# Plain fp32 matmuls for all dense products, and causal masks of all maxima tiles on TensorE

## The chip, the cores and the metric

One core of one Trainium2 chip runs the whole kernel. The metric is the device time in microseconds. TensorE does matmuls into eight PSUM banks of 512 fp32 columns; VectorE, ScalarE and GpSimd read and write tiles in SBUF and PSUM; SyncE issues most of the DMAs.

## The reference

The input x is (4, 1024, 256) in fp32. It is normalised over its last dimension, then an attention and a feed-forward network run on it side by side, and their results are combined:

```python
xn = layernorm(x)
# attention, 16 heads of 16 features
Q, K, V = xn @ Wq.T, xn @ Wk.T, xn @ Wv.T
scores = rope(Q) @ rope(K).T / 4
scores = where(causal, finfo.min, scores)
s = (softmax(scores) @ V) @ Wo.T
# feed-forward, 1024 inner features; fwht is a Walsh-Hadamard transform
h = fwht(xn * SU_ug) / 64
up, gate = h @ W_up.T * (Wscale_up * 64), h @ W_gate.T * (Wscale_gate * 64)
y = fwht(silu(gate) * up * SU_dp) / 64 @ W_down.T * (Wscale_dp * 64)
out = x + s * silu(y)
```

## The kernel before

The tokens are cut into eight chunks of 512. Activations lie transposed, features on the partitions and the 512 tokens of a chunk along the columns.

first_block folds the Hadamard transforms into the feed-forward weights (fold_weights, lines 708, 709 and 715, with plain fp32 operands), and then goes through the eight chunks: it normalises x, transposes it, forms Q and K (features, line 667) and V (values, line 681), rotates Q and K, and stores them in DRAM. The feed-forward jobs of the first chunks are put between (early_jobs): 'gate' and 'up' jobs (ffn_features, line 343) and 'down' jobs in quarters (ffn_down, line 353).

second_block runs the attention in 16 units (batch by group of four heads) and, beside it, the other feed-forward jobs and the output projection ('piece', line 1454). It is one list of rounds, five for each unit, the same on every engine. In a round TensorE does four tiles of maxima for the next unit (max_tile, line 1368), two steps of scores for the present one (scores, line 1391) and two of weighing (weigh, line 1413), and the round's jobs (jobs_at), one or two. Banks are handed out by a planner at build time (give, before_of); TensorE waits for the former holder of a bank in wait_banks.

A dense product in fp32 is done in three fp32r matmuls. Each operand has a high part (a copy rounded to fp32r) and a low part (the operand less the high part); the products high by high, high by low and low by high are added up in PSUM. The parts are made by:

- ScalarE: take_xh, kinds_high (which stays), weights_high, hidden_high (on GpSimd in the rounds, line 1254), high_part, end_high;
- VectorE: take_xl, weights_low, weights_rest, low_part, end_low;
- GpSimd: hidden_low (line 411), low_part, and one low part at the end (line 1328).

The exact maxima of the scores are found ahead of the exponentials. A unit has 20 tiles of maxima (TILES): 128 queries by up to 512 keys, of one or both pairs of heads, for the two row groups e = 0 and 1, which lie in two banks. Where a tile has both pairs (2w <= 512 columns; four tiles per unit lie on the diagonal so), TensorE adds the causal mask with four small bf16 matmuls (line 1379), and VectorE takes plain maxima of both banks (line 1686). The eight diagonal tiles of one pair get their mask from VectorE: tensor_tensor_reduce adds the triangle `tri` and takes the maximum, one bank at a time (line 1681).

SyncE, GpSimd and ScalarE work off their own lists in program order, so a waiting instruction holds all behind it. GpSimd's list in a round holds the cuts of the probabilities (cut_ahead, line 1249), hidden, hidden_low and the scaling of the heads. At the end (after the last round) come end_piece (line 1470), piece for the last chunk in two halves, divide, gate_last and the last stores.

Of the kernel before, what the change touches and what calls it, by code (L numbers as in the profile page):

```python
# [4 lines left out]
F32 = mybir.dt.float32  # L5
# [6 lines left out]
P = 128  # L12
# [22 lines left out]
LOWEST = -3e+38  # L35
# [84 lines left out]
for m, what in enumerate(sequence):  # L120
# [8 lines left out]
    for b in early_banks[turn]:  # L129
# [19 lines left out]
CHAIN = [{'load': -3, 'recip': -2, 'keep': -1, 'spread': 0, 'scale': 1, 'high': 2, 'low': 2, 'more': 3, 'piece': 5,  # L149
          'sum': 5, 'out': 6},  # L150
         {'load': 5, 'recip': 6, 'keep': 7, 'spread': 8, 'scale': 9, 'high': 10, 'low': 10, 'more': 11, 'piece': 12,
# [7 lines left out]
for what, later in (('load', -2), ('recip', -1), ('keep', -1), ('spread', 0), ('scale', 1), ('high', 2), ('low', 2)):  # L159
    chain_at[END + later, what] = LAST - 1  # L160
for what, later in (('load', 1), ('recip', 1), ('keep', 2), ('spread', 2), ('scale', 2), ('high', 3), ('low', 3)):
    chain_at[END + later, what] = LAST
# [117 lines left out]
HID_AT = 16512  # L280
WUG_AT = 69248
# [4 lines left out]
class Shared:  # L286

    def __init__(self, nc, ctx):
# [4 lines left out]
        self.hid_hi = nc.alloc_sbuf_tensor_at('hid_hi', [P, IB, CH], F32R, offset=HID_AT)  # L293
        self.hid_lo = nc.alloc_sbuf_tensor_at('hid_lo', [P, IB, CH], F32R, offset=HID_AT + 4 * IB * CH)
        self.ident = sb('ident', [P, P])
        self.tri = sb('tri', [P, CH])
# [4 lines left out]
        self.wug_hi = sb('wug_hi', [P, DC, 2 * INTER], F32R)  # L301
        self.wug_lo = sb('wug_lo', [P, DC, 2 * INTER], F32R)

        self.late = nc.alloc_sbuf_tensor_at('late', [P, 5 * DC, CH], F32, offset=WUG_AT)
        self.wd_hi = sb('wd_hi', [P, IB, D], F32R)
        self.wd_lo = sb('wd_lo', [P, IB, D], F32R)
        self.xh = sb('xh1', [P, DC, CH], F32R)
        self.xl = sb('xl1', [P, DC, CH], F32R)
# [13 lines left out]
        self.hid_ok, self.hh_ok, self.hl_ok, self.down_ok = (sem('hid_ok'), sem('hh_ok'), sem('hl_ok'), sem('down_ok'))  # L322
# [15 lines left out]
def ffn_features(pe, ps, sh, bank, ib, first_col, done):  # L338
    cols = slice(first_col + ib * P, first_col + (ib + 1) * P)
    terms = [(w, a, d) for d in range(DC)  # L340
             for w, a in ((sh.wug_hi, sh.xh), (sh.wug_hi, sh.xl), (sh.wug_lo, sh.xh))]
    for m, (w, a, d) in enumerate(terms):
        last = pe.matmul(ps[:, bank, :], w[:, d, cols], a[:, d, :], start=m == 0, stop=m == len(terms) - 1)  # L343
    last.then_inc(done, 1)


def ffn_down(pe, ps, sh, bank, n, o, q):
    per = IB // QUARTERS
    pe.wait_ge(sh.hl_ok, nth_hid(n, per * (q + 1)))
# [8 lines left out]
def gate_tanh(act, ps, sh, bank, n, ib):  # L358
    m = nth_hid(n, ib)
    act.wait_ge(sh.gate_ok, m + 1)  # L360
    if m >= NA:
        act.wait_ge(sh.hl_ok, m - NA + 1)
# [31 lines left out]
def hidden(pool, sh, n, ib):  # L394
# [7 lines left out]
def wait_hidden(eng, sh, n, ib):  # L402
    eng.wait_ge(sh.hid_ok, nth_hid(n, ib) + 1)
    if n:
        eng.wait_ge(sh.down_ok, nth_down(n - 1, DC - 1, ib // 2) + 1)


def hidden_low(pool, sh, n, ib):
    m = nth_hid(n, ib)
    pool.wait_ge(sh.hh_ok, m + 1)  # L410
    pool.tensor_tensor(sh.hid_lo[:, ib, :], sh.a_sb[:, m % NA, :], sh.hid_hi[:, ib, :].bitcast(F32),  # L411
                       op=ALU.subtract).then_inc(sh.hl_ok, 1)
# [7 lines left out]
def first_block(nc, ps, io, scr, sh):  # L420
# [4 lines left out]
    with ctx:  # L425
# [14 lines left out]
        wqkv_hi = sb('wqkv_hi', [P, DC, 3 * D], F32R)  # L440
# [1448 lines left out]
```

## Time and profile before

| | us |
|---|---|
| median of three runs | 804.27 |
| lowest and highest | 802.99, 805.40 |
| profiled execution, span | 804.6 |
| TensorE busy | 787.2 (98%) |
| VectorE busy | 566.7 (70%) |
| ScalarE busy | 497.8 (62%) |
| GpSimd busy | 411.1 (51%) |

The profile is of one execution. A matmul's start is recorded and its end is modelled, so that matmuls that follow each other overlap in the records: the duration of one is longer than the step from its start to the next start. "PE" is TensorE's matmuls, "PEld" its weight loads, which run beside them. The first block takes the first 212 us of the span.

### The profile page before, as it was taken

The page shows a single profiled execution, that of the slowest core. Times are in us where ns is not written, and L with a number is a line of the kernel's source. Part 1 is how long each engine was busy: PE and PEld are TensorE (multiplying, and loading weights), DVE is VectorE, ACT ScalarE, POOL GpSimd, SP SyncE. Part 2 cuts the span into 40 slices and gives each one's busy share as a digit, 9 for nine tenths or more (in the row PEclk, how much of TensorE's full clock was granted, in tenths as well). Part 3 has the DMA queues.
Part 4 walks back from the last instruction along what each step waited for, and adds up shares of the span by engine and source line. Part 5 has one row for each costly group of instructions (what it writes and reads, how often), then busy time and mean ns, then how long its engine had stood idle before and what let it go on. Part 6 is the DMA issues. An engine that isn't in the chain of part 4 may idle for free. (4 is left out here: it accounts for less than half of the span.)

```text
span 804.6 us, 14554 instructions
## 1 busy us (share of the span) xinstructions
PE 787.2 (98%) x5232; PEld 482.7 (60%) x5232; DVE 566.7 (70%) x1021; ACT 497.8 (62%) x686; POOL 411.1 (51%) x472
## 2 busy tenths in 40 slices
PE   8999999999999999999999999999999999999987
PEld 4678788888766555555555555555555555555545
DVE  5875545456686777777777777777777777777736
ACT  4576355463544777667777665677766677666472
POOL 3878678574742463321765434267453236746233
PEclk9999999999999999999999999999999999999997
DMA  9262444354541222333333453334344333445121
GB/s 319 84 199 96 158 156 158 106 131 145 182 113 39 65 77 60 91 107 107 103 107 110 122 171 93 95 108 132 115 114 142 98 105 95 133 130 170 67 87 70
DMA packets 61248, 95.71 MB, mean 119 GB/s; under 512 B 10553, under 2 KB 27641, under 8 KB 61177
## 3 DMA queue, kind: packets, MB, share of 16 engines
q1 hardware_dynamic: 59176, 92.42, 38.0%
q10 hardware_dynamic: 2000, 2.36, 0.9%
q8 instruction: 42, 0.69, 0.4%
q14 instruction: 30, 0.24, 0.1%
HBM read 57.54 MB, written 36.95 MB: 117 GB/s over the span
## 5 line engine op out<-in xcount | busy, mean ns | idle before, releaser
L1564 ACT ACTIVATE probs<-ps 128x1024 f32<-128x1024 f32 (+1 forms) x320 | 292.0, 938 | 93.7 <-PE ps L1391 92.0
L1686 DVE TENSOR_REDUCE mx<-ps 128x4 f32<-128x1024 f32 (+1 forms) x192 | 216.1, 1134 | 58.9 <-PE ps L1368 37.2
L1249 POOL TENSOR_SCALAR_AFFINE_SELECT probs<-probs 128x256 f32<-128x256 f32 (+1 forms) x192 | 92.6, 485 | 255.1 <-ACT probs L1564 254.5
L1681 DVE CUSTOM_DVE_ANT_0 ps<-ps,tri 128x512 f32<-128x512 f32 (+1 forms) x256 | 153.8, 652 | 48.4 <-PE ps L1368 48.3
L1413 PE MATMUL ps<-probs,v_ones 128*32 128x512 f32 (+3 forms) x1584 | 157.0, 486 | 0.1
L1391 PE MATMUL ps<-q_s,k_s 64*128 64x512 f32 (+3 forms) x768 | 143.7, 399 | 3.8 <-ACT probs L1564 1.4
L1368 PE MATMUL ps<-k_s,q_s 48*128 48x512 f32 (+3 forms) x768 | 134.7, 381 | 4.1 <-DVE mx L1686 0.8
L1391 PEld LDWEIGHTS ps<-q_s,k_s 64*128 64x128 f32 x768 | 67.0, 184 | 103.9 <-issue 53.6
L1368 PEld LDWEIGHTS ps<-k_s,q_s 48*128 48x128 f32 x768 | 69.5, 185 | 63.6 <-ACT probs L1564 38.2
L343 PE MATMUL ps<-xh,wug_hi 128*128 128x512 f32 x256 | 105.6, 413 | 1.0 <-DVE rot L898 1.0
L398 POOL TENSOR_TENSOR a_sb<-a_sb,u_sb 128x512 f32<-128x512 f32 x64 | 82.4, 1295 | 41.7 <-ACT u_sb L371 20.9
L343 PE MATMUL ps<-xl,wug_hi 128*128 128x512 f32 x256 | 100.1, 391 | 0.0
L343 PE MATMUL ps<-xh,wug_lo 128*128 128x512 f32 x256 | 100.1, 391 | 0.0
L411 POOL TENSOR_TENSOR hid_lo<-a_sb,hid_hi 128x512 fp32r<-128x512 f32 x64 | 83.4, 1314 | 3.5 <-ACT hid_hi L828 3.1
L384 DVE SCALAR_TENSOR_TENSOR a_sb<-a_sb,ps 128x512 f32<-128x512 f32 x64 | 43.7, 684 | 47.6 <-ACT a_sb L363 47.6
L363 ACT ACTIVATE a_sb<-ps,half_gate 128x512 f32<-128x512 f32 x64 | 44.1, 688 | 46.5 <-PE ps L343 35.6
L371 ACT ACTIVATE u_sb<-ps,half_both 128x512 f32<-128x512 f32 x64 | 44.0, 687 | 37.0 <-PE ps L343 35.7
L1413 PEld LDWEIGHTS ps<-probs,v_ones 128*32 128x32 f32 x1584 | 35.4, 108 | 45.1 <-issue 36.9
L343 PEld LDWEIGHTS ps<-xh,wug_hi 128*128 128x128 f32 x256 | 48.0, 187 | 23.6 <-issue 13.7
L353 PE MATMUL ps<-hid_hi,wd_hi 128*128 128x512 f32 x128 | 54.1, 423 | 0.6 <-POOL hid_lo L411 0.4
L343 PEld LDWEIGHTS ps<-xh,wug_lo 128*128 128x128 f32 x256 | 48.1, 188 | 10.7
L343 PEld LDWEIGHTS ps<-xl,wug_hi 128*128 128x128 f32 x256 | 48.2, 188 | 8.3
(151 smaller groups left out, 1061.5 us busy)
## 6 DMA issues: line engine op xcount, KB each, us to landing
scr_qk<-kinds SPq DMA_DIRECT2D x64, 256.0 KB, 2.4
q_s<-scr_qk SPq DMA_DIRECT2D x64, 128.0 KB, 2.8
k_s<-scr_qk SPq DMA_DIRECT2D x64, 128.0 KB, 3.0
scr_heads<-o_raw SPq DMA_DIRECT2D x30, 256.0 KB, 2.1
scr_v<-v_st SPq DMA_DIRECT2D x16, 256.0 KB, 2.9
q_s<-scr_qk SPq DMA_DIRECT2D x64, 64.0 KB, 3.0
k_s<-scr_qk SPq DMA_DIRECT2D x64, 64.0 KB, 3.1
v_raw<-scr_v SPq DMA_DIRECT2D x16, 256.0 KB, 2.8
```

Of the source, the lines that this page charges most:

```text
L343: last = pe.matmul(ps[:, bank, :], w[:, d, cols], a[:, d, :], start=m == 0, stop=m == len(terms) - 1)
L353: last = pe.matmul(ps[:, bank, :], w[:, ib, cols], h[:, ib, :], start=ib == 0 and k == 0, stop=ib == IB - 1 and k == 2)
L363: act.activation(sh.a_sb[:, m % NA, :], ps[:, bank, :], ACT.Tanh, scale=sh.half_gate[:, ib:ib + 1]).then_inc(sh.t_ok, 1)
L398: pool.tensor_tensor(sh.a_sb[:, m % NA, :], sh.a_sb[:, m % NA, :], sh.u_sb[:, m % NUP, :], op=ALU.mult).then_inc(sh.hid_ok, 1)
L411: pool.tensor_tensor(sh.hid_lo[:, ib, :], sh.a_sb[:, m % NA, :], sh.hid_hi[:, ib, :].bitcast(F32), op=ALU.subtract).then_inc(sh.hl_ok, 1)
L1249: pool.affine_select(out=part, in_=part, compare_op=ALU.is_ge, fill=0.0, base=0, pattern=pattern, channel_multiplier=-1).then_inc(cut, 1)
L1368: last = pe.matmul(ps[:, banks[e], n * w:(n + 1) * w], q[rows, i // TPC, p, i % TPC * P:(i % TPC + 1) * P], keys[rows, part, p, 0:w], star ...
L1391: last = pe.matmul(ps[:, banks[e], col:col + w], k_s[u % 2][rows, j // TPC, p, j % TPC * P:(j % TPC + 1) * P], q_s[u % 2][rows, c, p, q0:C ...
L1413: last = pe.matmul(ps[VW * h:VW * (h + 1), bank, lo:queries.stop], v_ones[u % 2][:, j, h, :], probs[:, nth_step(u, s) % 2, h // 2, h % 2, ...
L1564: act.activation(probs[:, n % 2, p, :, 0:w], ps[:, bank:bank + 2, 0:w], ACT.Exp, scale=SCALE).then_inc(exp_ok, 1)
L1681: last = dve.tensor_tensor_reduce(part_of, part_of, sh.tri[:, CH - w:CH], 1.0, LOWEST, ALU.add, ALU.max, mx[:, v % 2, kind, h, i % TPC:i % ...
L1686: last = dve.tensor_reduce(out[:, :, pairs[0]:pairs[0] + n], ps[:, banks[0]:banks[0] + 2, 0:n * w].rearrange('p e (x k) -> p e x k', x=n), ...
```

## The change

All dense products are done by one plain fp32 matmul each; high and low parts and the semaphores between them go. Only the parts of Q and K for the scores (kinds) stay. hidden writes its product straight to `hid` and waits for the down jobs of the chunk before; load_more puts x into a tile of its own, and waits for the sums of the chunk before. In max_tile every diagonal tile is masked by TensorE, and read_tile is one plain maximum of both banks.

```diff
 def ffn_features(pe, ps, sh, bank, ib, first_col, done):
     cols = slice(first_col + ib * P, first_col + (ib + 1) * P)
-    terms = [(w, a, d) for d in range(DC)
-             for w, a in ((sh.wug_hi, sh.xh), (sh.wug_hi, sh.xl), (sh.wug_lo, sh.xh))]
-    for m, (w, a, d) in enumerate(terms):
-        last = pe.matmul(ps[:, bank, :], w[:, d, cols], a[:, d, :], start=m == 0, stop=m == len(terms) - 1)
+    for d in range(DC):
+        last = pe.matmul(ps[:, bank, :], sh.wug[:, d, cols], sh.xt[:, d, :], start=d == 0, stop=d == DC - 1)
     last.then_inc(done, 1)
...
     for ib in range(per * q, per * (q + 1)):
-        for k, (w, h) in enumerate(((sh.wd_hi, sh.hid_hi), (sh.wd_hi, sh.hid_lo), (sh.wd_lo, sh.hid_hi))):
-            last = pe.matmul(ps[:, bank, :], w[:, ib, cols], h[:, ib, :], start=ib == 0 and k == 0,
-                             stop=ib == IB - 1 and k == 2)
+        last = pe.matmul(ps[:, bank, :], sh.wd[:, ib, cols], sh.hid[:, ib, :], start=ib == 0, stop=ib == IB - 1)
...
     pool.wait_ge(sh.u_ok, m + 1)
-    pool.tensor_tensor(sh.a_sb[:, m % NA, :], sh.a_sb[:, m % NA, :], sh.u_sb[:, m % NUP, :],
+    if n:
+        pool.wait_ge(sh.down_ok, nth_down(n - 1, DC - 1, ib // (IB // QUARTERS)) + 1)
+    pool.tensor_tensor(sh.hid[:, ib, :], sh.a_sb[:, m % NA, :], sh.u_sb[:, m % NUP, :],
                        op=ALU.mult).then_inc(sh.hid_ok, 1)
...
-def hidden_low(pool, sh, n, ib):
...
                 for o in range(DC):
                     cols = slice((2 * which + o) * P, (2 * which + o + 1) * P)
-                    terms = [(w, a, d) for d in range(DC)
-                             for w, a in ((wqkv_hi, xh[par]), (wqkv_hi, xl[par]), (wqkv_lo, xh[par]))]
...
+                    for d in range(DC):
+                        last = pe.matmul(ps[:, bank + o, :], wqkv[:, d, cols], xt[par][:, d, :], start=d == 0,
+                                         stop=d == DC - 1)
...
                 eng.wait_ge(scaled, ch + 1)
-                eng.wait_ge(low, ch + 1)
+                if ch:
+                    eng.wait_ge(res_ok, DC * ch)
...
-                masked = len(pairs) == 2
+                masked = part == i // TPC
...
                             cols = slice(SLOT * (e + 1 - late), SLOT * (e + 1 - late) + P)
-                            out = ps[:, banks[e], 0:2 * w].rearrange('p (x k) -> p x k', x=2)[:, :, w - P:w]
-                            rhs = sh.mask[rows, cols].rearrange('p (one k) -> p one k', one=1).to_broadcast([SLOT, 2, P])
+                            n = len(pairs)
+                            out = ps[:, banks[e], 0:n * w].rearrange('p (x k) -> p x k', x=n)[:, :, w - P:w]
+                            rhs = sh.mask[rows, cols].rearrange('p (one k) -> p one k', one=1).to_broadcast([SLOT, n, P])
                             last = pe.matmul(out, sh.one_hot[rows, cols], rhs, start=False, stop=late == 1)
...
-                if part == i // TPC and len(pairs) == 1:
-                    for e in range(2):
-                        h = NPAIR * e + pairs[0]
-                        part_of = ps[:, banks[e], 0:w]
-                        last = dve.tensor_tensor_reduce(part_of, part_of, sh.tri[:, CH - w:CH], 1.0, LOWEST,
-                                                        ALU.add, ALU.max, mx[:, v % 2, kind, h, i % TPC:i % TPC + 1])
-                else:
-                    n = len(pairs)
...
-                last.then_inc(tile_read, 1)
+                n = len(pairs)
+                out = mx[:, v % 2, kind, :, i % TPC].rearrange('p (e x) -> p e x', e=2)
+                dve.tensor_reduce(out[:, :, pairs[0]:pairs[0] + n],
+                                  ps[:, banks[0]:banks[0] + 2, 0:n * w].rearrange('p e (x k) -> p e x k', x=n),
+                                  axis=AX.X, op=ALU.max).then_inc(tile_read, 1)
```

The values (line 681), the pieces (line 1454) and the last pieces (line 1470) are changed in the same way as the features.

## Rows read from the trace of the kernel before

**Rows 1.** The page's part 1: busy us, share of the span, instructions

```profile
PE 787.2 (98%) x5232; PEld 482.7 (60%) x5232; DVE 566.7 (70%) x1021; ACT 497.8 (62%) x686; POOL 411.1 (51%) x472
```

**Rows 2.** Stages: span, then busy us (instructions) of PE, PEld, DVE, ACT, POOL; clock, DMA

```profile
100.00:120.00 20.00, 20.00 (x101) 16.95 (x100) 8.50 (x10) 12.36 (x21) 14.89 (x13) 1.00 0.47 158
...
500.00:600.00 100.00, 99.29 (x751) 53.48 (x749) 77.38 (x148) 70.49 (x95) 50.88 (x66) 1.00 0.39 109
```

**Rows 3.** TensorE's waits: line, releaser, us in total, times, longest us

```profile
PE ps L1391 <- ACT probs L1564: 1.4, 4, 0.5
...
PE ps L353 <- POOL hid_lo L411: 0.4, 1, 0.4
```

**Rows 4.** Records of the lines 708 and 715: count, duration min/median/max, first and last start

```profile
L708 PE MATMUL ps<-raw,had x16: 590/592/667, 8.4 to 28.1; 128*128 128x512 f32 x16
...
L715 PE MATMUL ps<-raw,had x8: 590/592/592, 37.9 to 48.5; 128*128 128x512 f32 x8
```

**Rows 5.** Weight loads in order of time, 8 to 13 us: start, duration, line

```profile
8.86 0.19 PEld L709 LDWEIGHTS ps<-raw,had 128*128 128x128 f32 x1 [0.24 <-issue]
...
11.43 0.14 PEld L653 LDWEIGHTS ps<-ident,x_sb 128*128 128x128 f32 x1 [0.24 <-issue]
```

**Rows 6.** All engines in order of time, 40 to 50 us: first and last of each run

```profile
43.84 0.40 PE L343 MATMUL ps<-xh,wug_hi 128*128 128x512 f32 x1
...
47.02 0.39 PE L343 MATMUL ps<-xh,wug_lo 128*128 128x512 f32 x1
...
49.20 0.19 PEld L681 LDWEIGHTS ps<-wqkv_hi,xh 128*128 128x128 f32 x1
...
49.54 0.19 PEld L681 LDWEIGHTS ps<-wqkv_hi,xh 128*128 128x128 f32 x1
```

**Rows 7.** TensorE by line and shape: one of three terms of each dense product

```profile
L343 PE MATMUL ps<-xh,wug_hi 128*128 128x512 f32 x256 | 105.6, 413 | 1.0 <-DVE rot L898 1.0
...
L353 PE MATMUL ps<-hid_hi,wd_hi 128*128 128x512 f32 x128 | 54.1, 423 | 0.6 <-POOL hid_lo L411 0.4
...
L667 PE MATMUL ps<-xh,wqkv_hi 128*128 128x512 f32 x64 | 25.4, 396 | 0.0
...
L681 PE MATMUL ps<-wqkv_hi,xh 128*128 128x256 f32 x64 | 19.0, 297 | 0.0
...
L1454 PE MATMUL ps<-o_hi,wo_hi 128*128 128x512 f32 x26 | 10.9, 420 | 0.8 <-DVE mx L1681 0.8
```

**Rows 8.** In order of time, 400.6 to 401.9 us: a masked tile and the load behind

```profile
400.86 0.12 PEld L1379 LDWEIGHTS ps<-mask,one_hot 64*128 64x128 bf16 x4
...
400.99 0.20 PEld L1391 LDWEIGHTS ps<-q_s,k_s 64*128 64x128 f32 x2
```

**Rows 9.** VectorE by line and shape: masked and plain maxima

```profile
L1686 DVE TENSOR_REDUCE mx<-ps 128x2 f32<-128x1024 f32 x128 | 155.1, 1223 | 37.2 <-PE ps L1368 37.2
L1681 DVE CUSTOM_DVE_ANT_0 ps<-ps,tri 128x512 f32<-128x512 f32 x128 | 85.5, 719 | 31.5 <-PE ps L1368 31.4
```

**Rows 10.** GpSimd by line and shape: the low parts of the hidden units

```profile
L411 POOL TENSOR_TENSOR hid_lo<-a_sb,hid_hi 128x512 fp32r<-128x512 f32 x64 | 83.4, 1314 | 3.5 <-ACT hid_hi L828 3.1
```

**Rows 11.** Waits of TensorE's weight loads, as in rows 3

```profile
PEld ps L1368 <- ACT probs L1564: 38.2, 57, 0.8
...
PEld ps L1391 <- ACT probs L1564: 19.6, 30, 0.9
```

**Rows 12.** In order of time, 402.3 to 405.1 us: maxima, scores, maxima

```profile
402.42 0.50 PE L1368 MATMUL ps<-k_s,q_s 48*128 48x512 f32 x2
...
402.75 0.40 PE L1391 MATMUL ps<-q_s,k_s 64*128 64x512 f32 x2
...
402.99 0.41 PE L1368 MATMUL ps<-k_s,q_s 48*128 48x512 f32 x2
```

**Rows 13.** In order of time, 778 to 805 us: before the last products

```profile
795.53 0.72 POOL L1328 TENSOR_TENSOR q_s<-o_raw,q_s 128x256 fp32r<-128x256 f32 x1 [0.71 <-ACT q_s L1616]
...
796.40 0.42 PE L1470 MATMUL ps<-q_s,end_hi 128*128 128x256 f32 x1 [0.90 <-POOL q_s L1328]
```

More of the change, by code:

```diff
@@ L157 @@
             chain_at[round_of(NG * (b + 1), 2) + later, what] = QC * b + c
-for what, later in (('load', -2), ('recip', -1), ('keep', -1), ('spread', 0), ('scale', 1), ('high', 2), ('low', 2)):
+for what, later in (('load', -2), ('recip', -1), ('keep', -1), ('spread', 0), ('scale', 1)):
     chain_at[END + later, what] = LAST - 1
-for what, later in (('load', 1), ('recip', 1), ('keep', 2), ('spread', 2), ('scale', 2), ('high', 3), ('low', 3)):
+for what, later in (('load', 1), ('recip', 1), ('keep', 2), ('spread', 2), ('scale', 2)):
     chain_at[END + later, what] = LAST
@@ L677, in values @@
                         tok = slice((2 * n + t) * P, (2 * n + t + 1) * P)
-                        terms = [(a, w, d) for d in range(DC)
-                                 for a, w in ((xh[par], wqkv_hi), (xh[par], wqkv_lo), (xl[par], wqkv_hi))]
-                        for m, (a, w, d) in enumerate(terms):
-                            last = pe.matmul(ps[:, bank + n, t * D:(t + 1) * D], a[:, d, tok], w[:, d, 2 * D:],
-                                             start=m == 0, stop=m == len(terms) - 1)
+                        for d in range(DC):
+                            last = pe.matmul(ps[:, bank + n, t * D:(t + 1) * D], xt[par][:, d, tok], wqkv[:, d, 2 * D:],
+                                             start=d == 0, stop=d == DC - 1)
                     last.then_inc(v_ok, 1)
@@ L1269, in scale_heads @@
                 last.then_inc(scaled, 1)
-            def low_part(ch):
-                pool.wait_ge(high, ch + 1)
-                pool.wait_ge(scaled, ch + 1)
-                for rows, o in parts_of(ch):
-                    last = pool.tensor_tensor(low_of(ch)[rows, o], heads_of(ch)[rows, o],
-                                              high_of(ch)[rows, o].bitcast(F32), op=ALU.subtract)
-                last.then_inc(low, 1)
             def add_x(ch, o):
@@ L1316, in _ @@
                     take_values(v)
-                if at(z, 'low') is not None and at(z, 'low') < LAST - 1:
-                    low_part(at(z, 'low'))
                 if at(z, 'scale') is not None and at(z, 'scale') < LAST:
@@ L1443, in piece @@
                     pe.wait_ge(o_taken, QC * (NU - 1) + m + 1)
-                pe.wait_ge(high, ch + 1)
-                pe.wait_ge(low, ch + 1)
+                if ch == LAST:
+                    pe.wait_ge(last_scaled, 1)
+                else:
+                    pe.wait_ge(scaled, ch + 1)
                 if ch == 0:
-                    pe.wait_ge(wo_ok, 1)
+                    pe.wait_ge(wo_in, 16)
                 cols = slice(o * P, (o + 1) * P)
                 whole = groups_of(ch) == NG
-                terms = [(w, a, d) for d in range(DC)
-                         for w, a in ((wo_hi, high_of(ch)), (wo_lo, high_of(ch)), (wo_hi, low_of(ch)))]
-                for n, (w, a, d) in enumerate(terms):
+                for d in range(DC):
                     rows = slice(0, rows_of(ch, d))
-                    last = pe.matmul(ps[:, bank_of[turn], queries], w[rows, d, cols], a[rows, d, queries], start=n == 0,
-                                     stop=whole and n == len(terms) - 1)
+                    last = pe.matmul(ps[:, bank_of[turn], queries], wo[rows, d, cols], heads_of(ch)[rows, d, queries],
+                                     start=d == 0, stop=whole and d == DC - 1)
                 if whole:
@@ L1467, in end_piece @@
                 cols = slice(o * P, (o + 1) * P)
-                terms = ((end_hi, fin_hi), (end_lo, fin_hi), (end_hi, fin_lo))
-                for n, (w, a) in enumerate(terms):
-                    last = pe.matmul(ps[:, end_bank(m, o), queries], w[:, cols], a[:, c, queries], start=False,
-                                     stop=n == len(terms) - 1)
-                last.then_inc(piece_ok, 1)
+                pe.matmul(ps[:, end_bank(m, o), queries], wo_end[:, cols], o_raw[c][:, queries], start=False,
+                          stop=True).then_inc(piece_ok, 1)
             def sums_to_rows(m):
@@ L1641, in _ @@
                     take_heads(u - 1, 1)
-                if at(z, 'high') is not None and at(z, 'high') < LAST - 1:
-                    high_part(at(z, 'high'))
                 if z < NR:
                     normalise_at(z)
-                if z < NR:
-                    for j in ups(z - 1):
-                        hidden_high(*j[1:])
                 if now:
@@ L1828, in _ @@
             divide(2)
-            end_low(2)
             for m in (1, 2):
```

277 lines of the change are left out of this document (56 added, 221 removed).

## Prediction

> **What bounds the kernel now.** The page's busy shares come first: TensorE 98%, with VectorE, ScalarE and GpSimd at 70, 62 and 51% [rows 1]. A share of 98% is not yet a bound, because a matmul's modelled end lies well behind the moment at which the next one starts. So the second view is the table of stages: in the first block (100 to 120 us) and in the attention rounds (500 to 600 us) TensorE has hardly a gap, at a granted clock of 1.00, while VectorE, ScalarE and GpSimd idle for a quarter to a half of the time [rows 2]. The third is TensorE's list of waits: its longest entry is 1.4 us in total, and what the change is partly about, the hidden units' low part on GpSimd, has held it up for 0.4 us in the whole run [rows 3]. The kernel is bound by what TensorE has to stream, nearly everywhere. The price of the change is therefore TensorE's steps from start to start, not the durations of the instructions and not the other engines' savings.
>
> **The dense products.** Each is now three fp32r matmuls (high by high, high by low, low by high) and becomes one plain fp32 matmul. The new form is already in the trace: the Hadamard folds are plain fp32. fold_weights calls line 708 eight times (four parts, two halves) and line 715 four times; the trace has 16 and 8 records of them [rows 4]. So one plain call is two records, a weight load and a matmul each. From the load at 8.86 us to the one at 11.43 us there are six steps at 128x512, 0.428 us each [rows 5]; a call is 2 x 0.428 = 0.857 us. The fp32r form: between 43.84 and 47.02 us lie fourteen steps of line 343, 0.227 us each [rows 6]; three are 0.681 us. The plain product is dearer by 0.176 us, a quarter, not cheaper. Counted [rows 7], dividing the records of three terms by three: 256 products of line 343 (768 records), 128 of line 353, 64 of line 667, and 28 of line 1454 at full width (26 of full rows, 2 of half). That is 476 x 0.176 = +83.8 us. Line 681 has 64 products of 256 columns: three steps are 49.54 - 49.20 = 0.34 us [rows 6], the plain form is half of 0.857, 0.43 us: +5.8 us. The few half-width products at the end come to about +1 us. Sum: +90 us. These steps were taken where TensorE runs without a wait; the gaps between jobs (a switch between row-tiled and full matmuls) stay as they are. Bounds: if a part of the extra above 0.213 us per fp32r step is not gone with the form but moves to the gaps, I take 8 us off or put 2 us on: +82 to +92.
>
> The Trainium skill (FP8 and Floating Point Precision, TensorE Precision Notes) says that a true fp32 product takes four passes through the array. That speaks against this change: 4 x 0.2133 us for 512 columns would be 0.853 us against three passes. By it the sum would be the same within 3 us; the two records of 0.428 us agree with it.
>
> **The masks.** Of the 20 tiles of maxima of a unit four (two pairs of heads each) get their causal mask from TensorE; the eight diagonal tiles of one pair get theirs on VectorE. Now TensorE adds it to all: 16 units x 8 tiles x 4 = 512 more small bf16 matmuls, in 128 groups of two steps, as two row groups run side by side. The trace shows them only at 256 columns: the first loads at 400.86 us, the load of the scores behind at 400.99, which is when the second step starts; a step is 0.12 to 0.13 us and the two 0.24 us [rows 8]. The new ones have 128 columns. Lower bound, the steps shrink with the columns: 0.12 us. Upper bound, they don't, since the 0.2 us load of the next fp32 weights [rows 8] can't hide behind a short mask: 0.24 us. I take 0.17, nearer the lower end, since the stream of the first step halves surely and only the load behind the second is laid bare: 128 x 0.17 = +22 us (15 to 31).
>
> On the weights of these masks the Trainium skill (TensorE: Matmul & The Clock Gate, Weight-path perf modes) says that non-fp32 weights of 128 columns load fast. That would put the first step at its lower bound; the sum would be 2 or 3 us lower.
>
> **What is taken away.** VectorE: in each tile two masked maxima of 0.72 us at 512 columns become one plain maximum of both banks, 1.22 us at two times 512 [rows 9]; over 128 tiles that is 128 x (1.44 - 1.22) = 28 us less work at least. GpSimd loses 83.4 us on line 411 alone [rows 10], ScalarE the casts of the high parts, VectorE the low parts of x and of the weights. All this lies beside TensorE, and as TensorE gets slower the cover gets better. Worth of it on the path: the loads of lines 1368 and 1391 often come late behind ScalarE's exponentials (57 and 30 times, 38.2 and 19.6 us of the load path's idle time) [rows 11], and some behind VectorE. Those idle times lie mostly under a running matmul; what is laid bare is about the length by which a late load outlasts it, some 0.1 us each: from the maxima at 402.42 us to the scores at 402.75 it is 0.33 us, from these to the next maxima at 402.99 only 0.24 [rows 12]. Twice the 87 events named, to cover VectorE's, would be 17 us. The exponentials themselves don't get shorter, only the dense jobs between them longer and the banks of the masked tiles free 0.2 us sooner. I take 4 us off (0 to 17).
>
> **Start and end.** At the start TensorE works on the folds while the high and low parts are made, so nothing is gained. At the end the last chain runs through a high part on ScalarE, a low part on GpSimd of 0.72 us and then the first of the last products at 796.40 us [rows 13]; with the copies gone this is about 1.5 us shorter, and the plain products behind it are dearer by as much. Taken as -1 us.
>
> **Moved waits.** GpSimd's hidden now waits for the products of the chunk before, ahead of writing; the cuts of the probabilities are queued behind it. By the order of jobs all of a chunk's downs are issued before the next chunk's gates, so it finds the wait met. SyncE's load_more waits for the sums of the previous chunk, which lie rounds before it; the stores queued behind aren't touched. Both cost nothing as long as this order holds; if GpSimd did stop there, the weighing step would be late next.
>
> **Sum**, against the profiled execution: 804.6 + 90 + 22 - 4 - 1 = 911.6 us; the median of the three runs, 804.27, is 0.3 us below it. I write 911.
>
> **Rivals.**
> - Faster: a plain product costs one record, 0.43 us, if the second record of the folds were an artefact of the trace or if the compiler split only those. Then 476 x (0.428 - 0.681) = -120 us, line 681's 64 x (0.214 - 0.34) = -8, masks and the rest +17: about 693 us. It decides for faster as soon as a plain product is below 0.681 - 17/476 = 0.645 us. Against it: the start of what follows the two records moves with both of them, so the array is held for both. Chance 0.03.
> - The others' relief is worth its full 17 us and the masks only 15: 804.6 + 87 + 15 - 17 - 1 = 889 us. For it: so many loads end behind ScalarE and VectorE. Against: ScalarE's exponentials, which it waits for, are untouched. Chance 0.14.
> - The masks cost more than their steps: VectorE gets each diagonal tile later by the mask, and TensorE, which comes back to the bank pair, waits again for the length of a mask, 0.15 us a tile: 804.6 + 92 + 31 + 19 = 947 us at the most. For it: VectorE is at 77% in the rounds [rows 2]. Against: it loses 28 us of work just there. Chance 0.08.
> - My forecast, a TensorE that stays the bound and pays its steps: chance 0.75.
>
> **Numbers.** The range takes in the bounds of the dense products, masks and relief without all of them falling together: 893 to 925 us. A measurement of this kernel can't tell less than about 0.3% from no change. Slower by more than that: 0.96; faster 0.03, all from the first rival; within it 0.01.
>
> **What would show it.** In the changed profile: lines 343, 353, 667 and 681 with two records for each product at steps of 0.43 us (0.21 for 681); TensorE still at 98%, and GpSimd down by over 80 us, VectorE by over 28, on a longer span; the first block, with 224 of the products and all of line 681, longer by some 45 us, the rounds by some 62; 128 more groups of masks, with the instruction behind each starting 0.12 to 0.24 us later. It is wrong if the records of the dense lines step by 0.21 us, if TensorE's waits add up to tens of microseconds, or if the granted clock leaves 1.00 in the rounds.

## Result and profile after

The changed kernel takes 894.58 us (median of 4 runs, 893.22 to 894.7) against 804.12 us (4 runs of the kernel before on the same chip): a ratio of 1.112, 95% interval 1.110 to 1.113. That is 90 us slower where 107 had been forecast, near the low edge of the range. The profiled execution spans 893.0 us; a span is some 1.7 us shorter than the device time of the same execution (894.7 us here). One execution in experiment 7 (1422 us) and one in experiment 10 (1455 us) ran far longer than the others of their kernel, for a reason that isn't known, and no ratio here uses them.

From the page of the changed kernel, the busy line [rows 1], the granted clock of TensorE in 40 slices, and three groups of instructions:

```profile
PE 880.6 (99%) x5190; PEld 404.1 (45%) x5190; DVE 516.9 (58%) x591; ACT 472.3 (53%) x642; POOL 289.1 (32%) x366
...
PEclk9999999999999999999999999999999999999999
...
L331 PE MATMUL ps<-xt,wug 128*128 128x512 f32 x512 | 235.0, 602 | 0.0
...
L340 PE MATMUL ps<-hid,wd 128*128 128x512 f32 x256 | 119.1, 605 | 0.0
...
L386 POOL TENSOR_TENSOR hid<-a_sb,u_sb 128x512 f32<-128x512 f32 x64 | 82.3, 1288 | 101.9 <-ACT u_sb L357 41.4
```

Line 331 (343 before) has 512 records for its 256 products, line 340 (353 before) 256 for its 128: two records a product, with no exception. TensorE has fewer matmuls and is busy longer; the three other engines have given up 9 to 19 points of their shares, and the kernel is slower all the same. The same two stages of the changed kernel as in [rows 2], same columns:

```profile
100.00:120.00 20.00, 20.00 (x61) 10.71 (x60) 7.49 (x16) 6.10 (x9) 6.25 (x6) 1.00 0.16 59
500.00:600.00 100.00, 99.80 (x750) 44.52 (x752) 65.80 (x68) 60.72 (x81) 26.93 (x43) 1.00 0.38 114
```

and the longest of TensorE's own waits, against [rows 3] (for whom, total us, times, longest):

```profile
PE ps L1268 <- DMA q_s<-shift: 2.0, 2, 1.0
PE ps L1268 <- ACT probs L1434: 1.3, 3, 0.5
PE ps L1268 <- DVE mx L1524: 1.0, 5, 0.2
```

TensorE has hardly a gap, the other engines idle for a third to three quarters of the rounds, and none of its waits adds up to more than 2 us. The weight loads of the plain products, from the timeline of the changed kernel (start, duration, engine, line):

```profile
439.83 0.19 PEld L331 LDWEIGHTS ps<-xt,wug 128*128 128x128 f32 x1 [0.24 <-issue]
440.26 0.19 PEld L331 LDWEIGHTS ps<-xt,wug 128*128 128x128 f32 x1 [0.24 <-issue]
```

One every 0.43 us, the step of the folds in [rows 5].

**Where the 90 us are.** The starts of three instructions cut both traces into stages: the first matmul of maxima (line 1368, 1244 after) at 212.0 us before and 253.2 after; the last weighing at 791.3 and 881.7; the last end piece at 800.6 and 889.0. So the first block is longer by 41 us, the rounds (579.3 to 628.5 us) by 49, and the end is shorter by 2. These 2 us are not the change's: the clock of TensorE in the profiled execution of the kernel before was at its lower level from 796.6 us on, as the last digit of its page shows,

```profile
PEclk9999999999999999999999999999999999999997
```

and in the profiles of experiments 1, 4, 6 and 7, which keep the three-term products at the end but have the full clock there, the same stretch takes 7.3 to 7.7 us, like the 7.3 of the changed kernel. For each line I add, record by record, the time from each start to the start of TensorE's next matmul:

```
                         before    after   more   forecast   per product, before / after
343 -> 331                184.5    227.9   43.4     45.1      0.721 / 0.890   (256 products)
353 -> 340                 95.7    114.5   18.8     22.5      0.748 / 0.895   (128)
667 -> 628                 44.6     54.9   10.3     11.3      0.697 / 0.858   (64)
681 -> 640                 23.7     27.6    3.9      5.8      0.370 / 0.431   (64, 256 columns)
1454 -> 1331               27.2     30.7    3.5      5.9      (with the half-width ones)
sum, dense                375.7    455.6   80       90.6
masks, 1379 -> 1256        14.2     35.2   21.0     22
maxima, 1368 -> 1244      103.4     93.6   -9.8
scores, 1391 -> 1268      109.7    107.5   -2.2     -4 for these three
weighing, 1413 -> 1290    148.0    147.3   -0.7
all else                   53.6     53.8    0.2     -1
span                      804.6    893.0   88.4
```

### The profile page after: what moved, and what is told of

It reads as the page before. It is cut to its first block, busy times and chain, and to the rows that moved or that the text cites. A ratio compares the mean times of both kernels' runs of the same rounds, so it can differ in the third digit from the quotient of the medians.

```text
span 893.0 us, 13806 instructions
## 1 busy us (share of the span) xinstructions
PE 880.6 (99%) x5190; PEld 404.1 (45%) x5190; DVE 516.9 (58%) x591; ACT 472.3 (53%) x642; POOL 289.1 (32%) x366
## 4 chain that ended last, share of the span: by engine, by line
PE 67%; DVE 1%; ACT 1%; issue 1%; DMA 1%; SPq 0%; DVEq 0%; ACTq 0%
PE ps L1290 15%; PE ps L331 15%; PE ps L1268 11%; PE ps L1244 9%; PE ps L340 8%; PE ps L1331 3%; PE ps L1256 3%; DVE mx L1524 1%; DMA q_s<-shift 1%; ACT probs L1434 1%; PE ps L1342 0%; ACT y_sb L364 0%; DVE y_sb L376 0%; PE ps L1303 0%; PE ps L1310 0%
## 5 line engine op out<-in xcount | busy, mean ns | idle before, releaser
L1524 DVE TENSOR_REDUCE mx<-ps 128x2 f32<-128x1024 f32 (+3 forms) x320 | 349.4, 1115 | 151.4 <-PE ps L1256 91.7
L331 PE MATMUL ps<-xt,wug 128*128 128x512 f32 x512 | 235.0, 602 | 0.0
L331 PEld LDWEIGHTS ps<-xt,wug 128*128 128x128 f32 x512 | 93.1, 190 | 108.1 <-issue 105.9
L340 PE MATMUL ps<-hid,wd 128*128 128x512 f32 x256 | 119.1, 605 | 0.0
L386 POOL TENSOR_TENSOR hid<-a_sb,u_sb 128x512 f32<-128x512 f32 x64 | 82.3, 1288 | 101.9 <-ACT u_sb L357 41.4
L340 PEld LDWEIGHTS ps<-hid,wd 128*128 128x128 f32 x256 | 46.1, 189 | 52.8 <-issue 50.9
L1256 PE MATMUL ps<-mask,one_hot 64*128 64x128 bf16 (+1 forms) x768 | 62.3, 240 | 0.0
L628 PE MATMUL ps<-xt,wqkv_raw 128*128 128x512 f32 x128 | 57.2, 592 | 0.0
L364 ACT ACTIVATE y_sb<-ps,half_down 128x512 f32<-128x512 f32 x16 | 11.0, 688 | 75.6 <-PE ps L340 75.6
L530 POOL TENSOR_TENSOR rot<-rot 128x512 f32<-128x512 f32 x16 | 20.3, 1267 | 67.9 <-DVE rot L837 67.9
```

What stands on the lines that cost most here:

```text
L331: last = pe.matmul(ps[:, bank, :], sh.wug[:, d, cols], sh.xt[:, d, :], start=d == 0, stop=d == DC - 1)
L340: last = pe.matmul(ps[:, bank, :], sh.wd[:, ib, cols], sh.hid[:, ib, :], start=ib == 0, stop=ib == IB - 1)
L386: pool.tensor_tensor(sh.hid[:, ib, :], sh.a_sb[:, m % NA, :], sh.u_sb[:, m % NUP, :], op=ALU.mult).then_inc(sh.hid_ok, 1)
L628: last = pe.matmul(ps[:, bank + o, :], wqkv[:, d, cols], xt[par][:, d, :], start=d == 0, stop=d == DC - 1)
L1256: last = pe.matmul(out, sh.one_hot[rows, cols], rhs, start=False, stop=late == 1)
L1524: dve.tensor_reduce(out[:, :, pairs[0]:pairs[0] + n], ps[:, banks[0]:banks[0] + 2, 0:n * w].rearrange('p e (x k) -> p e x k', x=n), axis=A ...
```

## The experiments

The forecast rested on one theory: TensorE is the bound, and what it streams more or less is paid in full. The rivals: the relief of the other engines is worth something, or the masks cost more than their steps. Ratios are against the kernel before on the same chip: 804.67 us in the first four experiments, 804.13 in the next four, 804.18 in the last two.

**1. The masks alone.** The kernel before, with the eight tiles' masks on TensorE and plain maxima, the dense products unchanged.

```
-                masked = len(pairs) == 2
+                masked = part == i // TPC
...
+                            n = len(pairs)
+                            out = ps[:, banks[e], 0:n * w].rearrange('p (x k) -> p x k', x=n)[:, :, w - P:w]
...
-                if part == i // TPC and len(pairs) == 1:
-                    (per head: dve.tensor_tensor_reduce(part_of, part_of, sh.tri[...], ...))
-                else: (dve.tensor_reduce over both banks)
+                (dve.tensor_reduce over both banks, for every tile)
```

> The kernel before with the second part of the change alone: TensorE masks all diagonal tiles, VectorE takes plain maxima; the dense products stay three fp32r matmuls. Theory S (TensorE's steps set the time, relief of VectorE is worth next to nothing, a mask costs about 0.1 us a tile because it hides part of a gap that was there anyway): 128 x 0.1 = +13 us, 817 us, ratio 1.016. Theory R (masks cost the 0.17 us of the prediction, +22 us, and some 10 us come back because the banks are read sooner): +12 us as well, so this run alone does not tell them apart, only together with the one in which nobody masks these tiles. Neither: under +5 us or over +25 us.

Measured: 814.2 us, 1.0117 (1.0100 to 1.0133), so +9.4 us, less than the 12 to 13 of either theory.

**2. The dense products alone.** The changed kernel, with the masks back where they were.

```
-                masked = part == i // TPC
+                masked = len(pairs) == 2
...
-                (dve.tensor_reduce over both banks, for every tile)
+                if part == i // TPC and len(pairs) == 1:
+                    (per head: dve.tensor_tensor_reduce(part_of, part_of, sh.tri[...], ...))
+                else: (dve.tensor_reduce over both banks)
```

> The changed kernel with the masks back on VectorE, so the dense products alone are changed. Theory S, from the steps of the changed trace: the dense lines take 81 us more from start to start than before, +78 to +83 us, 882 to 887 us, ratio 1.10. Theory R, by which the relief of ScalarE and GpSimd on the path is worth up to 17 us: about +70 us, 874 us. The step I predicted, 90 us of dense products with no relief: 894 us.

Measured: 880.63 us, 1.0943 (1.0921 to 1.0964), so +75.9 us (0.0943 x 804.6), between the two theories (+70 and +78 to 83). The two halves add up to 85, the whole change gives 90. The uncertainty of the three ratios together is about 2.5 us, so most of the 5 us between them is real: something is gained by either half and can be gained only once. Experiment 4 shows where.

**3. The changed kernel without the new masks,** plain maxima kept, so that only TensorE's mask steps differ. The eight tiles' masks are left out of the computation.

```
-                masked = part == i // TPC
+                masked = len(pairs) == 2
```

> The changed kernel with the eight diagonal tiles of one pair left unmasked by everybody (that part of the computation is left out: their maxima run over later keys too) and read by plain maxima. It gives the price of the new masks on TensorE. Theory S: 0.1 us a tile, 13 us below the changed kernel, 881 us. Theory R: 0.17 us a tile, 22 us below, 872 us.

Measured: 877.99 us, 1.0915 (1.0897 to 1.0933). The masks cost 1.1118 - 1.0915 = 0.0203 of 804, 16.3 us, or 0.127 us for each of the 128 tiles, between the two theories (13 and 22 us). Against experiment 2, the same TensorE work with the cheaper reading by VectorE, it is 2.6 us less, VectorE's relief in the kernel of plain products; the two intervals overlap, so this figure is hardly clear of noise.

**4. The same on the side of the kernel before:** its eight tiles unmasked (left out of the computation), plain maxima.

```
-                if part == i // TPC and len(pairs) == 1:
-                    (per head: dve.tensor_tensor_reduce)
-                else: (dve.tensor_reduce over both banks)
+                (dve.tensor_reduce over both banks, for every tile)
```

> The kernel before with the same eight tiles left unmasked (left out of the computation) and read by plain maxima: VectorE's relief without TensorE's masks. Theory S: TensorE's steps are the same, 802 to 804 us, ratio 0.997 to 1.000. Theory R: the banks free earlier are worth some 10 us, 794 us, ratio 0.988.

Measured: 798.47 us, 0.9927 (0.9912 to 0.9941). Experiment 1 less this one is the masks' price again: 15.7 us, 0.123 us a tile. And VectorE's relief is worth 5.9 us here, more than a theory of TensorE's steps alone allows and less than the full one. The first block is as long as before (212.0 and 211.9 us); 2.2 us of it come at the beginning of the rounds (first score of line 1391 at 253.0 us before, at 250.8 here), the rest later. A part of the 2.2 us is the clock. TensorE's matmuls in the kernel before:

```profile
238.41 0.50 PE L1368 MATMUL ps<-k_s,q_s 48*128 48x512 f32 x2 [0.77 <-DVE mx L1686]
239.45 0.44 PE L1368 MATMUL ps<-k_s,q_s 48*128 48x384 f32 x2 [0.54 <-DVE mx L1681]
...
242.69 0.63 PE L353 MATMUL ps<-hid_lo,wd_hi 128*128 128x512 f32 x1
243.12 0.61 PE L353 MATMUL ps<-hid_hi,wd_lo 128*128 128x512 f32 x1
243.55 0.42 PE L353 MATMUL ps<-hid_hi,wd_hi 128*128 128x512 f32 x1
243.80 0.40 PE L353 MATMUL ps<-hid_lo,wd_hi 128*128 128x512 f32 x1
```

TensorE waits 0.77 and 0.54 us for the maxima of lines 1686 and 1681, and from 240.2 to 243.6 us the same matmul steps by 0.43 us instead of 0.24: the lower level of its clock (1.2 GHz; the granted clock was 0.53 from 240 to 243 us), eight steps, some 1.6 us. Neither experiment 4 nor the changed kernel has such a stretch there. It isn't in every execution: the mean clock of the 17 executions of the kernel before that go with experiments 5 to 8 goes from 0.995 to 1.000, and experiment 6, with still longer masked maxima, has none there in its profile.

What both halves counted stands in the steps of the lines of maxima, scores and weighing. They are 361.1 us before, 5.5 less in experiment 4 (the relief of the masked maxima alone), 7.3 less in experiment 2 (the dense products alone) and 9.0 less in experiment 3, which has both. 5.5 + 7.3 - 9.0 = 3.8 us are in either half and come once only: most of the 5 us. Experiment 2 leaves the masked maxima on VectorE, so its 7.3 us come from the longer dense jobs between, or from the casts that ScalarE, VectorE and GpSimd no longer make; which of these was not tested apart.

**5. GpSimd's relief.** The changed kernel, where GpSimd computes each hidden product twice, the first time into a spare tile: it gets back the length of hidden_low, the largest part of what it had lost.

```
+    pool.tensor_tensor(sh.spare[:, m % 2, :], sh.a_sb[:, m % NA, :], sh.u_sb[:, m % NUP, :], op=ALU.mult)
     pool.tensor_tensor(sh.hid[:, ib, :], sh.a_sb[:, m % NA, :], sh.u_sb[:, m % NUP, :],
```

> The changed kernel with GpSimd doing each product of the hidden units twice (the first into a spare tile), which gives back 64 operations of 1.3 us, the load that the low parts were. Theory S: it all lies beside TensorE, 894 to 896 us, the same as the changed kernel. Theory R (relief of GpSimd counts): 900 us or more.

Measured: 893.31 us, 1.1116 (1.1102 to 1.1130), no different from the changed kernel's 1.1118. From its page, the busy line and the added group:

```profile
PE 879.5 (99%) x5190; PEld 403.8 (45%) x5190; DVE 519.8 (58%) x591; ACT 472.0 (53%) x642; POOL 371.5 (42%) x430
...
L387 POOL TENSOR_TENSOR spare<-a_sb,u_sb 128x512 f32<-128x512 f32 x64 | 81.3, 1270 | 71.9 <-issue 39.6
```

82 of the 122 us by which GpSimd had been relieved were worth nothing here. ScalarE's relief, 25 us of busy time (497.8 to 472.3), was not tested by itself.

**6. Masks all on VectorE.** The opposite of the change, and a candidate for a faster kernel: before, with the masks of the two-pair tiles too added by VectorE, head by head.

```
-                masked = len(pairs) == 2
+                masked = False
...
-                if part == i // TPC and len(pairs) == 1:
+                if part == i // TPC:
                     for e in range(2):
-                        (one masked maximum)
+                        for n, p in enumerate(pairs):
+                            (one masked maximum each)
```

> The change's second part the other way round, in the kernel before: VectorE masks the four two-pair tiles too, one head at a time, and TensorE masks nothing. TensorE loses 64 x 0.24 = 15 us of steps, VectorE gains about 64 x 1.2 = 75 us of work, in the rounds from 77% to about 88%. Theory S: what TensorE loses comes off, -10 to -15 us, 790 to 794 us. Rival B (VectorE's longer hold of the bank pair becomes a wait of TensorE of some 0.3 us a tile): 64 x 0.3 = 19 us back, 804 to 810 us.

Measured: 807.08 us, 1.0042 (1.0029 to 1.0055): slower. It rids TensorE of 64 groups of masks at 0.24 us [rows 8], which would be 15 us. The traces show less: from the last maxima matmul of such a tile to TensorE's next instruction that is no mask it is 21.4 us before in all 64 tiles, of which 7 lie ahead of the masks, and still 17.7 here without them, since the step from the last maxima matmul to another kind of matmul (0.28 us on average) is longer than the step to a mask (0.11 us). So the masks' going saves about 4 us, the kernel has lost 3 on balance, and VectorE's longer reading costs some 7 us, 0.1 us a tile (an estimate from these figures). TensorE's longest waits there:

```profile
PE ps L1392 <- DVE mx L1688: 3.5, 13, 0.4
PE ps L1368 <- DVE mx L1683: 2.5, 3, 1.4
PE ps L1392 <- DVE mx L1683: 2.1, 8, 0.4
```

They are all on VectorE's maxima now. With two smaller ones they add up to 8.8 us, against 2.3 before, which fits the 7 us. The time lies in the range of my rival, but not by its sum: both what it gave to the masks and what it took for the wait were more than twice too large.

**7. The narrowest of these only** (two pairs of 128 columns).

```
-                masked = len(pairs) == 2
+                masked = len(pairs) == 2 and w > P
...
-                if part == i // TPC and len(pairs) == 1:
+                if part == i // TPC and (len(pairs) == 1 or w == P):
                     (one masked maximum for each head, as in experiment 6)
```

> The same as the last run for the narrowest two-pair tiles alone (128 keys, two of a unit): 32 x 0.24 = 8 us less for TensorE, about 32 x 1.2 = 38 us more for VectorE. Theory S: -5 to -8 us, 796 to 799 us. Rival B: no gain, 803 us or more.

Measured: 804.23 us, 1.0002 (0.9993 to 1.0011). Give and take are equal. Of the three ways tried to move masks (experiments 1, 6 and 7) none gains.

**8. Does the theory hold downwards?** If TensorE's steps are paid in full when added, the third term of each gate and up product (wug_lo by xh, 256 matmuls at 0.227 us [rows 6], 58 us) should give 58 us when left out. This kernel computes the products without that term.

```
-             for w, a in ((sh.wug_hi, sh.xh), (sh.wug_hi, sh.xl), (sh.wug_lo, sh.xh))]
+             for w, a in ((sh.wug_hi, sh.xh), (sh.wug_hi, sh.xl))]
```

> The kernel before without the third term (low part of the weights by high part of x) of the gate and up products: 256 matmuls of 128x512 are left out of the computation. Theory S (TensorE is the bound, with room below): 256 x 0.227 = -58 us, 746 us, ratio 0.928. Rival B (the other engines are close behind, VectorE at 77% and ScalarE at 70% in the rounds): half of it or less comes through, 775 us or more.

Measured: 781.19 us, 0.9720 (0.9703 to 0.9737): 22.5 us of the 58. My theory fell there, and the rival stated beforehand holds. TensorE's longest waits, and the table of stages of this kernel (columns as in [rows 2]); the last row, set apart, is the kernel before in the first of these stretches:

```profile
PE ps L1368 <- DVE mx L1686: 6.5, 15, 0.8
PE ps L653 <- DVE rot L898: 4.8, 2, 2.4
PE ps L1368 <- DVE mx L1681: 4.6, 14, 0.8
```

```profile
50.00:100.00 50.00, 45.33 (x226) 37.41 (x226) 32.78 (x51) 27.60 (x44) 41.62 (x32) 1.00 0.38 127
100.00:150.00 50.00, 46.82 (x229) 39.23 (x228) 29.35 (x45) 27.74 (x45) 35.99 (x30) 0.97 0.41 137
...
120.00:125.00 5.00, 4.21 (x24) 4.12 (x23) 3.62 (x7) 3.67 (x6) 5.00 (x6) 0.66 0.10 36
500.00:600.00 100.00, 96.87 (x744) 50.21 (x742) 79.76 (x152) 71.81 (x95) 57.23 (x70) 1.00 0.41 118
```

```profile
50.00:100.00 50.00, 49.58 (x246) 41.44 (x245) 30.10 (x49) 27.85 (x46) 38.92 (x31) 1.00 0.38 127
```

In the first block TensorE is at 91% instead of 99, GpSimd at 83%; TensorE waits 4.8 us in two places for VectorE's rotation. Behind the first of these waits stands GpSimd:

```profile
113.85 2.54 POOL L411 TENSOR_TENSOR hid_lo<-a_sb,hid_hi 128x512 fp32r<-128x512 f32 x2
115.23 0.69 ACT L363 ACTIVATE a_sb<-ps,half_gate 128x512 f32<-128x512 f32 x1 [4.27 <-POOL hid_lo L411]
115.95 0.69 DVE L384 SCALAR_TENSOR_TENSOR a_sb<-a_sb,ps 128x512 f32<-128x512 f32 x1 [4.09 <-ACT a_sb L363]
119.05 1.07 PE L653 MATMUL ps<-ident,x_sb 128*128 128x128 f32 x8 [2.39 <-DVE rot L898]
```

The low parts on GpSimd (line 411) hold ScalarE for 4.27 us, ScalarE holds VectorE, and VectorE gets to its rotations only then. Twice in that block (at 120.8 and 168.6 us) and once just behind it (216.4 us), each within three microseconds of waits of 0.7 to 2.4 us on VectorE, the granted clock falls to the lower level for some 3.4 us: in the five microseconds from 120 it is 0.66 on average, with GpSimd never idle. The block gives 9 us for 25 us of steps, the rounds 17 for 33. In the rounds most of what is missing lies in one step, from a score (line 1391) to the maxima behind it (line 1368): 61.1 us in the kernel before and 72.9 here, over the same 226 places.

**9. Is it VectorE's load?** The two-term kernel, with experiment 4's plain maxima, so some 20 us less busy time for VectorE (571.3 to 551.7 us); it leaves out the third term and the eight tiles' masks.

```
(the edits of experiments 4 and 8 together)
```

> The kernel before without the third term of the gate and up products and with the eight diagonal tiles read by plain unmasked maxima (both left out of the computation). Dropping the term alone brought 22.5 us of the 58 it takes on TensorE. Theory V (VectorE, for whose maxima TensorE waits 11 us in that trace, is what comes next in the rounds): with 28 us and more of its work gone at least 15 us more come off, 766 us or less, ratio 0.95. Rival (ScalarE's exponentials or the order itself are next): only the 6 us that the plain maxima brought alone, 775 us.

Measured: 775.02 us, 0.9637 (0.9621 to 0.9653): 6 us less than the two-term kernel, the same 6 us as in the kernel before. If VectorE's load had become the bound of the rounds, its 20 us would have shown. (In the profiled executions the rounds are 7.3 us shorter and the first block 2.3 us longer, with 6.8 us at the lower clock there.) TensorE still waits for the maxima:

```profile
PE ps L1368 <- DVE mx L1679: 7.5, 21, 0.8
```

So in the rounds it is the turn-around of a bank pair (scores, a maximum of 1.2 us, scores again), or what orders the jobs, rather than the sum of VectorE's work. Which of the two stays open; ScalarE's exponentials, the rival beforehand, were not varied in any experiment.

**10. The knee in the changed kernel.** Its gate and up jobs with the first of their two products alone; 128 of the 256 plain products are left out, 110 us.

```
-    for d in range(DC):
-        last = pe.matmul(ps[:, bank, :], sh.wug[:, d, cols], sh.xt[:, d, :], start=d == 0, stop=d == DC - 1)
+    last = pe.matmul(ps[:, bank, :], sh.wug[:, 0, cols], sh.xt[:, 0, :], start=True, stop=True)
```

> The changed kernel with only the first of the two products of each gate and up job (the other half of the features is left out): 128 products of 0.857 us, 110 us less for TensorE. Theory S+ (in the changed kernel the other engines have so little left that TensorE's time comes off whole): 894.6 - 110 = 785 us, ratio 0.976. Theory K (the other engines are as close behind as in the kernel before, where 58 us of steps gave 22.5): about 894.6 - 90 to - 95, as the first 90 us bring it back to 804 and the next 20 give 40%: 796 to 800 us.

Measured: 798.34 us, 0.9932 (0.9916 to 0.9949), 95 us less than the changed kernel by the two ratios. By line the steps fall from 227.9 to 121.8 us, 106. The first block gives its whole share (253.2 to 206.6 us, 47 of 48), the rounds 48 of 62: they come to 580.9 us, close to the 579.3 of the kernel before. The table of stages of this kernel for most of the rounds, then of the two-term kernel:

```profile
300.00:700.00 400.00, 395.23 (x3123) 175.01 (x3121) 288.70 (x294) 268.94 (x353) 129.83 (x195) 1.00 0.38 111
```

```profile
300.00:700.00 400.00, 388.60 (x2973) 201.44 (x2970) 315.10 (x599) 280.78 (x366) 191.81 (x256) 1.00 0.40 115
```

and the longest wait of TensorE here:

```profile
PE ps L1243 <- DVE mx L1523: 8.0, 18, 0.7
```

Three kernels with different dense forms have their rounds at 579 (before), 581 (this one) and 562 us (two terms), with TensorE at 99, 99 and 97% in the stretches shown. These three fit a knee near 580 us of rounds: above it TensorE's steps come through, below it no longer in full. They differ in their masks and copies too, so the place of the knee is an estimate. In the first block this kernel, with no high and low parts to make, falls to 207 us at full price; the two-term kernel, which still makes them, comes to 203 us with 16 of its 25 us of steps not realised. Since it was to go further down, to 187 us, the two don't show by themselves that the reliefs count there; the 4.27 us for which line 411 held ScalarE (experiment 8) speak for it.

## Why the prediction was right, and where its sizes were off

- **The bound.** Right, in the direction asked: 80 us of dense steps were added and 76 arrived alone (experiment 2). The profile of experiment 2 is 74.3 us longer than that of the kernel before, because its steps of maxima, scores and weighing are 7.3 us shorter and those of its masks 1.4 longer; the profiled execution of the kernel before was itself some 1.7 us longer than the median one. But the argument ("nearly everywhere" bound by what TensorE streams) was too general. TensorE at 98% with waits of 1.4 us tells what more work costs, not what less is worth: 58 us removed brought 22.5.
- **Two records a plain product.** Right: 512, 256 and 128 records on lines 331, 340 and 628, and 0.43 us between them. The rival of one record is dead. The four passes of the Trainium skill (FP8 and Floating Point Precision, TensorE Precision Notes) agree in the time: 0.858 us for a product of line 628, against an estimate of 4 x 0.2133 = 0.853 us; the trace shows two records and not four.
- **+0.176 us a product, +90 us in all.** The step whose size failed: it is 0.17, 0.147 and 0.161 us on the three large lines, and 80 us in all, below my lower bound of 82 (against the profiles of experiments 1 and 6, whose dense lines had no half-clock stretch and took 373.6 and 372.8 us, it is 82 to 83). The plain side was right (0.858 to 0.895 us); the fp32r side was taken from the best stretch of the trace, fourteen steps without interruption [rows 6]. Over all records it was 0.240 us on line 343 and 0.249 on line 353, where a step at a switch of shapes is dear in either form, but there are three to a product before and two after. Line 353 had the half-clock stretch besides, some 1.6 us. Line 681's step was 0.123 us, not 0.113. I had the sums of the trace at hand and used the clean steps.
- **Masks, +22 us.** Too much as a price: 16.3 and 15.7 us (experiments 3 and 1 less 4), 0.12 to 0.13 us a tile. The masks' own steps were sized rightly: from the first mask of one of the 128 new groups to TensorE's next other instruction it is 0.170 us on average. The changed kernel's timeline has both kinds:

```profile
438.21 0.30 PE L1256 MATMUL ps<-mask,one_hot 64*128 64x128 bf16 x4
438.44 2.84 PE L331 MATMUL ps<-xt,wug 128*128 128x512 f32 x6
...
445.72 0.12 PEld L1256 LDWEIGHTS ps<-mask,one_hot 64*128 64x128 bf16 x4 [0.15 <-issue]
445.73 0.29 PE L1256 MATMUL ps<-mask,one_hot 64*128 64x128 bf16 x4
445.80 0.19 PEld L1268 LDWEIGHTS ps<-q_s,k_s 64*128 64x128 f32 x2
445.82 0.42 PE L1268 MATMUL ps<-q_s,k_s 64*128 64x384 f32 x2
```

  In 62 groups scores or maxima follow, which are loaded into a part of the array's rows (48 or 64 of 128 in the form column), as the masks are, and the next matmul starts some 0.10 us after the first mask (445.73 to 445.82); in 66 weighing or a product over all 128 rows follows, after 0.22 us (438.21 to 438.44). So the fp32 load isn't laid bare behind a short mask of the first kind, and the second kind comes near my upper bound. What the sum left out is the step ahead of the masks: it is shorter to a mask than to what came there before, and line 1244 steps 98.8 us in experiment 3 but 93.6 with the new masks. That is 5 of the 6 us by which the price was too high.
- **Relief, -4 us (0 to 17).** Too small, within its bounds: maxima, scores and weighing step 9.0 us less in experiment 3, which has no new masks, than before. The masked maxima's share of it is 5.9 us in the kernel before and 2 to 3 in the changed one; 82 us given back to GpSimd cost nothing. The "28 us at least" of work taken from VectorE by the masks are some 20: half of the tiles are 384 columns wide, and the two readings of a tile overlap. That the full relief would come (the rival at 889 us) is wrong by its own terms, though the time lies between it and the forecast: what made the time lower than the forecast was the dense steps by 10 us and the steps of maxima, scores and weighing by 9.
- **Dearer masks by the wait on the bank pair (947 us).** Wrong: TensorE waits 1.0 us for the maxima at line 1268 and 1.0 us at 1244. The mechanism exists, though: in experiment 6, where VectorE's reading gets longer instead of shorter, TensorE's waits for it grow from 2.3 to 8.8 us, 0.1 us a tile.
- **Start and end, -1 us.** Not seen: the 2 us by which the end is shorter are the clock of the profiled execution before. **Moved waits, nothing:** right. GpSimd's waits at line 386, as far as the profile names what ended them, are nearly all for ScalarE and VectorE, none for a product of line 340:

```profile
POOL hid L386 <- ACT u_sb L357: 41.4, 14, 6.3
...
POOL hid L386 <- DVE a_sb L370: 18.5, 4, 8.4
```

- **The stages.** First block +41 us (45 forecast), all of it dense steps. Rounds +49 (62 forecast): of the 13 us between, some 4 are dense steps, 1 is the masks' own and some 9 are maxima, scores and weighing, which got 13 us shorter where I had taken 4.

By the steps the difference of the spans is 80 + 21 - 13 = 88 us, 804.6 to 893.0. The forecast added its terms to a span, 804.6 us, and compared it with the median device time, 804.27 us, from which it is some 1.7 us apart in the same execution. The profiled execution was about as much longer than the median one, which hid this. The range held the result (894.58 us) by less than 2 us: the bound, its two records and the direction were right, while the two sizes that were off, dense steps and relief, erred to the same side; a little more and the number would have been a miss.

No kernel here is faster than the one before with the whole computation; those below it leave a part out.

## What to carry to other kernels

Price a form of matmul by the time from start to start over all of its records in the trace, not over its best stretch. A short instruction put between two others changes the step ahead of it too. Plain fp32 is dearer than three fp32r products, and what the other engines were spared, 50 us of busy time on VectorE, 25 on ScalarE and 122 on GpSimd, gave back 9 us at the most of the 101 that went onto an engine without a gap. That an engine is full prices what is added to it; what is taken from it must be measured, since the next bound may be a few microseconds below.

## What the runs showed of the hardware

- One plain fp32 matmul of 128x512 is two weight loads and two matmuls, 0.43 us apart; the fp32r one is a single step of 0.227 us in a clean stretch. The ratio of the plain form to three fp32r ones is 1.26 there and 1.23 over line 343.
- TensorE's clock fell to the lower level (1.2 GHz) in the middle of the work, for 3.4 us or twice that: once in the profiles of the kernel before and of experiment 7, twice in those of experiments 9 and 10, three times in the two-term kernel, where TensorE had had waits just before; the changed kernel, with hardly any, kept a granted clock of 1.00 throughout. The four executions of the two-term kernel had mean clocks of 0.987 to 0.993, those of the kernel before on the same chip 0.995 to 1.000. So taking work from TensorE cost a part of its own gain.
- Behind four masks of 128 columns in two row groups the next matmul starts 0.10 us after the first mask where it uses a part of the rows too, and after 0.22 us where it uses all 128; behind masks of 256 columns it is 0.15 us in most cases.
- Of two masked maxima behind each other on VectorE the second starts before the first has ended, so that a tile of 512 columns is read in 1.41 us with them, and in 1.22 us by one plain maximum of both banks.
